# A graph layer and a selective scan in one kernel: the front of a chunk packed into steps 7 to 14, and the products of a chunk split over two rounds

### Which function is being tuned?

```python
h = relu(layernorm(x))
x = x + relu(adj @ (item_feat @ W_item.T + b_item) + h @ W_user.T + b_user)      # layer 0

h = relu(layernorm(x))
h = relu(adj @ h @ gcn_w + gcn_b)                                                # layer 1
h = layernorm(h) * ln_g + ln_b
xc, z = split(h @ w_in, 2)                       # 256 channels each
u = silu(causal_conv4(xc) + conv_b)
dbc = u @ w_xp                                   # dt (8), B (16), C (16)
dt = softplus(dbc[:, :8] @ w_dt + b_dt)
for each node l, in order:                       # state: 256 x 16
    state = exp(dt[l] * A) * state + dt[l] * B[l] * u[l]
    y[l] = state @ C[l]
x = x + ((y + u * D_skip) * silu(z)) @ w_out
```

### Which lines change?

TensorE makes 51 of the 78 tiles of chunk a in steps 6 to 15 of a round and the other 27, with the rest of 16 rows, in steps 0 to 5 of the next, in which the chunk is f. `STEP_TILES` says how many tiles stand in each step ahead of the front's products, behind them, and at the end. The front of chunk f moves: ScalarE's copy of the sum from step 0 to step 7, gcn on TensorE from step 1 to 6, centre and var to step 7, the convolution from step 6 to 9, the x projection from 8 to 10, the dt product from 10 to 11; ScalarE's front lies in steps 7 to 13. The products of z, the gate and the skip term move out of the front's round to steps 0 to 2 of the round in which the chunk is scanned. On SyncE the loads of the groups follow the new order of use. Matmuls and element operations are the same in number and size.

```diff
@@ -36,10 +36,15 @@
 
 
 FRONT_ACT = ["h", "square", "lnvar", "rstd", "norm", "tail_hi", "tail_lo", "norm_hi", "u0", "u1",
-             "skip0", "skip1", "b_rows", "dbc_hi", "raw0", "abs0", "raw1", "abs1", "dexp", "one_e", "dln", "w_less_1",
-             "gate0", "gate1"]
+             "b_rows", "dbc_hi", "raw0", "abs0", "raw1", "abs1", "dexp", "one_e", "dln", "w_less_1",
+             "skip0", "skip1", "gate0", "gate1"]
 FRONT_DVE = ["scaled", "norm_lo", "dbc_lo", "dt_sum", "dt", "dtu"]
-LAST_FRONT = {5: "norm_lo", 13: "dt_sum", 14: "dtu"}
+LAST_FRONT = {13: "dt_sum", 14: "dtu"}
+TURN = 6
+STEP_TILES = [(5, 0, 0), (0, 4, 0), (5, 0, 0), (5, 0, 0), (0, 4, 0), (4, 0, 0),
+              (1, 4, 0), (0, 2, 3), (5, 0, 0), (4, 0, 0), (2, 1, 0), (4, 1, 0), (6, 0, 0), (6, 0, 0), (6, 0, 0), (6, 0, 0)]
+HEAD = sum(sum(k) for k in STEP_TILES[TURN:])
+HEAD_GROUPS = HEAD // GT
 FRONT_PE = ["gcn", "centre", "var", "xc0", "xc1", "dbc", "dt0", "dt1", "z0", "z1"]
 
 
@@ -398,17 +403,19 @@
                                  ).then_inc(out_stored, 16)
 
             def one_round(a, f, s, t, par):
-                for g in range(NG):
+                if t is not None:
+                    load_x1(t, par)
+                if f is not None:
+                    for g in range(HEAD_GROUPS, NG):
+                        load_adj(1, f, g, par)
+                for g in range(HEAD_GROUPS):
                     if a is not None:
                         load_adj(1, a, g, 1 - par)
-                    if t is not None and g == 2:
-                        load_x1(t, par)
-                    if t is not None and g == 18:
+                    if t is not None and g == 7:
                         store_out(t, par)
-                    if f is None and s is None and t is None and g == 16:
-
-                        store_x1(NC - 1)
-                        sp.wait_ge(x1_stored, (NC + 1) * 16)
+                if f is None and s is None and t is None:
+                    store_x1(NC - 1)
+                    sp.wait_ge(x1_stored, (NC + 1) * 16)
 
             rounds(one_round)
             sp.wait_ge(out_stored, (NC + 1) * 16)
@@ -689,28 +696,43 @@
                     keep_state(*((t, NS - 1) if n == 0 else (s, n - 1)))
                     if n % 2 == 1:
                         load_b(*scan_index(s, f, n + 3))
+                    if s is not None and n == 0:
+                        w = width(s)
+                        for h in range(HALF):
+
+                            if s >= 2:
+                                act.wait_ge(projected, s - 1)
+                            nc.scalar.activation(ysum[1 - par][:, h, 0:w], u[1 - par][:, h, 0:w], ACT.Identity,
+                                                 scale=skip_c[:, h:h + 1]).then_inc(front_act, 1)
+                    if s is not None and n == 2:
+                        w = width(s)
+                        for h in range(HALF):
+                            act.wait_ge(front_pe, pe_at(s, f"z{h}"))
+                            if s >= 2:
+                                act.wait_ge(gated, 2 * (s - 1))
+                            nc.scalar.activation(gate[1 - par][:, h, 0:w], misc[h][:, 0:w],
+                                                 ACT.Silu).then_inc(front_act, 1)
+                        nc.scalar.preload_act_table_set(EXP_LN)
                     if f is None:
                         continue
                     w = width(f)
-                    if n == 0:
+                    if n == 7:
 
                         if f >= 1:
                             act.wait_ge(front_dve, dve_at(f - 1, "dt_sum"))
                         keep_acc(f, f + NC, par, g_s).then_inc(acc_read, 1)
-                    if n == 1:
                         act.wait_ge(front_pe, pe_at(f, "gcn"))
                         nc.scalar.activation(h_s[:, 0:w], misc[0][:, 0:w], ACT.Relu,
                                              bias=gcn_b_c[:, :]).then_inc(front_act, 1)
-                    if n == 2:
+                    if n == 8:
                         act.wait_ge(front_pe, pe_at(f, "centre"))
                         nc.scalar.activation(g_s[:, 0:w], misc[1][:, 0:w], ACT.Square).then_inc(front_act, 1)
-                    if n == 3:
                         act.wait_ge(front_pe, pe_at(f, "var"))
                         nc.scalar.activation(g_s[:, 0:w], misc[0][:, 0:w], ACT.Ln,
                                              bias=eps_c[:, :]).then_inc(front_act, 1)
                         act.wait_ge(front_act, act_at(f, "lnvar"))
                         nc.scalar.activation(g_s[:, 0:w], g_s[:, 0:w], ACT.Exp, scale=-0.5).then_inc(front_act, 1)
-                    if n == 5:
+                    if n == 9:
                         act.wait_ge(front_dve, dve_at(f, "scaled"))
                         nc.scalar.activation(h_s[:, 0:w], h_s[:, 0:w], ACT.Identity, bias=ln_b_c[:, :],
                                              scale=ln_g_c[:, :]).then_inc(front_act, 1)
@@ -726,21 +748,13 @@
                                                      scale=0.0).then_inc(front_act, 1)
                         act.wait_ge(front_act, act_at(f, "tail_lo"))
                         nc.scalar.activation(norm_hi[:, PAST:PAST + w], h_s[:, 0:w], ACT.Copy).then_inc(front_act, 1)
-                    if n == 7:
+                    if n == 10:
                         for h in range(HALF):
                             act.wait_ge(front_pe, pe_at(f, f"xc{h}"))
                             nc.scalar.activation(u[par][:, h, 0:w], misc[h][:, 0:w], ACT.Silu,
                                                  bias=conv_b_c[:, h:h + 1]).then_inc(front_act, 1)
                         nc.scalar.preload_act_table_set(EXP_LN)
-                    if n == 8:
-                        act.wait_ge(front_act, act_at(f, "u1"))
-                        for h in range(HALF):
-
-                            if f >= 2:
-                                act.wait_ge(projected, f - 1)
-                            nc.scalar.activation(ysum[par][:, h, 0:w], u[par][:, h, 0:w], ACT.Identity,
-                                                 scale=skip_c[:, h:h + 1]).then_inc(front_act, 1)
-                    if n == 9:
+                    if n == 11:
                         act.wait_ge(front_pe, pe_at(f, "dbc"))
 
                         if f >= 1:
@@ -764,6 +778,7 @@
                                 act.wait_ge(front_dve, dve_at(f - 1, "dt"))
                             nc.scalar.activation(ta[:, h, 0:w], bank_[:, 0:w], ACT.Abs,
                                                  bias=b_dt_c[:, h:h + 1]).then_inc(front_act, 1)
+                    if n == 13:
                         act.wait_ge(front_act, act_at(f, "abs1"))
                         nc.scalar.activation(ta[:, :, 0:w], ta[:, :, 0:w], ACT.Exp, scale=-1.0).then_inc(front_act, 1)
                         act.wait_ge(front_act, act_at(f, "dexp"))
@@ -772,13 +787,6 @@
                         nc.scalar.activation(gh[:, :, 0:w], tb[:, :, 0:w], ACT.Ln).then_inc(front_act, 1)
                         act.wait_ge(front_act, act_at(f, "dln"))
                         nc.scalar.activation(tb[:, :, 0:w], tb[:, :, 0:w], ACT.Copy, bias=-1.0).then_inc(front_act, 1)
-                    if n == 13:
-                        for h in range(HALF):
-                            act.wait_ge(front_pe, pe_at(f, f"z{h}"))
-                            if f >= 2:
-                                act.wait_ge(gated, 2 * (f - 1))
-                            nc.scalar.activation(gate[par][:, h, 0:w], misc[h][:, 0:w], ACT.Silu).then_inc(front_act, 1)
-                        nc.scalar.preload_act_table_set(EXP_LN)
                     if n == STEPS - 1:
                         decays(f, 0, par)
 
@@ -975,6 +983,11 @@
                     return
                 for n in range(STEPS):
                     scans(s, n)
+                    if f is not None and n == 9:
+                        w = width(f)
+                        dve.wait_ge(front_act, act_at(f, "norm_hi"))
+                        nc.vector.tensor_tensor(norm_lo[:, PAST:PAST + w], h_s[:, 0:w],
+                                                norm_hi[:, PAST:PAST + w].bitcast(F32), ALU.subtract).then_inc(front_dve, 1)
                     if n + 1 < NS:
                         drives(s, n + 1, 1 - par)
                     else:
@@ -992,15 +1005,11 @@
                     if f is None:
                         continue
                     w = width(f)
-                    if n == 4:
+                    if n == 8:
                         dve.wait_ge(front_act, act_at(f, "rstd"))
                         nc.vector.tensor_tensor(h_s[:, 0:w], misc[1][:, 0:w], g_s[:, 0:w],
                                                 ALU.mult).then_inc(front_dve, 1)
-                    if n == 5:
-                        dve.wait_ge(front_act, act_at(f, "norm_hi"))
-                        nc.vector.tensor_tensor(norm_lo[:, PAST:PAST + w], h_s[:, 0:w],
```

(68 more changed lines are left out.)

### Where does the old version spend its time?

The page is one execution under the profiler, slowest core; times in us unless marked ns, Lnnn a source line. Parts: engine busy times, 40 slices in busy tenths (PEclk is TensorE's granted clock), DMA queues, the critical chain, the costliest instruction groups (busy, mean ns, idle before and its releaser), DMA issues. The chain is left out here.

```text
span 2982.4 us, 29454 instructions
## 1 busy us (share of the span) xinstructions
PE 2851.6 (96%) x9913; PEld 1792.5 (60%) x9913; DVE 2570.8 (86%) x2366; ACT 1812.5 (61%) x2449; POOL 891.9 (30%) x453
## 2 busy tenths in 40 slices
PE   8999999999999999999999999999999999999842
PEld 7788878878887887444555455445554554455521
DVE  7888888888888884049999999999999999999998
ACT  6888888878888885145555455555554555455543
POOL 5100000000000001015445454454544555545554
PEclk9999999999999999999999999999999999999955
DMA  9999999999999999788888888888888888888511
GB/s 341 356 360 361 369 364 359 369 372 356 365 369 362 361 367 328 287 292 295 297 294 293 292 295 292 312 297 297 289 295 289 300 293 309 299 296 275 182 57 38
DMA packets 232333, 911.50 MB, mean 306 GB/s; under 512 B 22131, under 2 KB 84533, under 8 KB 231669
## 3 DMA queue, kind: packets, MB, share of 16 engines
q1 hardware_dynamic: 206708, 825.81, 76.4%
q10 hardware_dynamic: 24704, 82.57, 8.1%
q0 software_dynamic: 768, 1.23, 0.1%
HBM read 898.65 MB, written 10.88 MB: 305 GB/s over the span
## 5 line engine op out<-in xcount | busy, mean ns | idle before, releaser
L1084 PE MATMUL acc<-adjb,node_h 128*128 128x512 f32 (+1 forms) x3120 | 1354.3, 582 | 0.0
L867 DVE TENSOR_TENSOR adj_lo<-adjb,adj_hi 128x1536 fp32r<-128x1536 f32 (+1 forms) x520 | 888.6, 1729 | 186.1 <-ACT adj_hi L578 183.9
L1084 PEld LDWEIGHTS acc<-adjb,node_h 128*128 128x128 f32 x3120 | 591.2, 190 | 660.8 <-issue 644.7
L475 POOL TENSOR_TENSOR ysum<-ysum,weighted 128x1024 f32<-128x1024 f32 (+1 forms) x320 | 738.3, 2307 | 745.1 <-DVE weighted L950 591.2
L578 ACT ACTIVATE adj_hi<-adjb 128x1536 fp32r<-128x1536 f32 (+1 forms) x520 | 745.4, 1451 | 188.2 <-PE acc L1077 115.8
L935 DVE TENSOR_TENSOR_SCAN hist<-decay,state,drive 128x512 f32<-128x512 f32 (+1 forms) x640 | 766.9, 1240 | 2.6 <-ACT decay L636 0.2
L1075 PE MATMUL acc<-adj_hi,item_lo 128*128 128x512 f32 (+1 forms) x1560 | 614.0, 394 | 4.9 <-DVE adj_lo L867 4.6
L1076 PE MATMUL acc<-adj_lo,item_hi 128*128 128x512 f32 (+1 forms) x1560 | 611.0, 392 | 0.0
L636 ACT ACTIVATE decay<-dt,Aneg_c 128x512 f32<-128x512 f32 (+1 forms) x640 | 418.6, 702 | 313.4 <-DVE hist L935 241.1
L1077 PE MATMUL acc<-adj_hi,item_hi 128*128 128x512 f32 (+1 forms) x1560 | 601.3, 385 | 0.0
L919 DVE TENSOR_TENSOR drive<-dtu,b_rep 128x1024 f32<-128x1024 f32 (+1 forms) x320 | 388.3, 1214 | 35.0 <-DVE hist L935 1.4
(11 more groups left out here) (135 smaller groups left out, 1811.5 us busy)
## 6 DMA issues: line engine op xcount, KB each, us to landing
adjb<-in_adj_main SPq DMA_DIRECT2D x988, 768.0 KB, 6.1
b_rep<-b_dram ACTq DMA_DIRECT2D x152, 512.0 KB, 5.7
adjb<-in_adj_last SPq DMA_DIRECT2D x52, 408.0 KB, 4.8
x_in<-in_x SPq DMA_DIRECT2D x19, 256.0 KB, 6.6
x_dram<-x_s SPq DMA_DIRECT2D x19, 256.0 KB, 6.7
x_in<-x_dram SPq DMA_DIRECT2D x19, 256.0 KB, 7.2
out_rows<-x_in SPq DMA_DIRECT2D x19, 256.0 KB, 5.7
node_h<-in_featT SPq DMA_DIRECT2D x3, 1280.0 KB, 9.0
```

The source lines that it names most:

```text
L475: nc.gpsimd.tensor_tensor(y, y, weighted[m % 2][:, :, 0:w], ALU.add).then_inc(summed, 1)
L867: nc.vector.tensor_tensor(adj_lo[:, slot, :, 0:w], adjb[:, slot, :, 0:w], adj_hi[:, k % SPLIT, :, 0:w].bitcast(F32), ALU.subtract).then_in ...
L1084: ins = nc.tensor.matmul(acc[par][:, 0:w], node_h[:, cols], adjb[:, slot, j, 0:w], start=(t == 0), stop=False)
```

### How fast was the old version?

| | |
|---|---|
| time, median of 3 runs | 2985.31 us (2984.86 to 2985.37) |
| time of the profiled execution | 2984.21 us |
| its span | 2982.4 us |
| mean granted TensorE clock | 0.976 |
| busy over the span: PE, DVE, ACT, POOL | 96%, 86%, 61%, 30% |
| first and last scan (start) | 1299.8 us, 2971.7 us |
| ACT decay, one half (L636), mean | 702 ns |
| ACT state (L666), mean | 190 ns |
| ACT copy of the sum (L562), mean | 587 ns |
| ACT b_s (L748), mean | 580 ns |

### Did it help?

Change in run time: +2.0%.

| | before | after |
|---|---|---|
| time, median | 2985.09 us | 3046.07 us (3043.95 to 3047.71) |
| ratio, 95% interval | | 1.0204 (1.0186 to 1.0222) |
| span of the profiled execution | 2982.4 us | 3042.9 us |
| first `weighted` of the scan | 1315.15 us | 1289.99 us |
| period of a full round | 85.35 us | 90.57 us |

The kernel became slower by 61 us. The period is the mean distance between VectorE's additions to `x_in` from 1403 to 2762 us (before: 1425 to 2791 us). It grew by 5.2 us.

The account below looks back on a forecast made before the run. The prediction took TensorE (85.0 us a round) and VectorE (83.2 us plus about 1.5 of waits) as both nearly full. It summed 2985 - 23 for the earlier start + 43 for longer rounds = 3005 us, range 2968 to 3020.

Parts of the forecast that it names:

- The earlier start: Before the scan: 27 tiles of chunk 1 move behind its start, at 0.86 us each, 23 us earlier.
- The closed chain: Front, VectorE's step 6 to dbc_parts: gcn after 4.8 us, then 28.0 us; VectorE waits 3.8 us instead of 1.2.
- The growth of the period: Full rounds: from about 85.1 to 87.3 to 87.9 us, 17 rounds x 2.2 to 2.8 = 37 to 48 us.
- the middle of the forecast, 87.6 us: Period of a full round after the change, forecast as 87.3 to 87.9 us.
- VectorE's work of 83.2 us: VectorE per round: 16 steps of 4.82 us and seven front operations make 83.2 us, besides waits of about 1.5.
- The wait for dln: VectorE at step 13, where ScalarE follows the same late chain: perhaps 0.5 us more waiting.
- The way to the other side: If the front's chain fits its steps, the period stays at TensorE's 85.1 us: 2985 - 23 = 2962 us; faster 0.22.

### Why was the prediction right in direction and wrong in size?

The change split the products of a chunk over two rounds and packed its front into steps 7 to 14. The measured time went from 2985 to 3046 us. The prediction was 3005 us with a range of 2968 to 3020; slower was right, and the time lies outside the range.

**The main cause.** In the changed kernel TensorE's gcn (the first product of the front) stands in step 6, but ScalarE copies the sum that gcn reads in step 7, behind the scan of step 6, the decays and the state. TensorE idles 2.8 us there in each full round, comes back at half its clock, and everything down to `dbc_parts` (the result of the x projection, of which VectorE makes the low part) is late. VectorE, nearly full before, has to wait for it. With this copy alone moved from step 7 to 6 the kernel took 2974.65 us, 71 us less; with the copy left in place and three tiles of `adj` put ahead of gcn, 2974.50 us. And the kernel before, with nothing packed and only the copy and the relu behind it put one step later, so that the copy is one step behind gcn, took 3041.43 us, 57 us more. There the clock stayed at 1.00 in most rounds, and VectorE waited mostly for `c_all` (2.6 us a round), which the late TensorE spreads late.

**The earlier start (predicted 23 us).** Twenty-seven tiles leave the stretch before the scan can begin. VectorE's first `weighted` came at 1289.99 instead of 1315.15 us, 25.2 us earlier. Right.

**The closed chain (predicted: gcn 4.8 us into step 6, 28.0 us to the end of the x projection, a wait of 3.8 us for `dbc_parts`, 3 us of idle TensorE).** Measured in a middle round 4.4, 29.7, 3.5 and 2.8 us, and 30.7 instead of 29.7 in the round after it. The path was right. The terms named for gcn's start (scan 2.45, decays 1.3, state 0.2, copy 0.6) add up to 4.55 us and not to 4.8, close to the measured 4.4. The 28.0 us hold at full clock: with the wait filled by matmuls this chain took 28.1 us, and the other 1.7 to 2.7 us are the slow clock. That the wait for `dbc_parts` still came out near the forecast is partly luck: the chain was later than forecast, but so was VectorE, which had already waited 1.6 us for the scaling of the layer norm and 0.7 for `c_all`.

**The growth of the period (predicted 2.2 to 2.8 us) is the step that failed.** It was 5.2 us, 85.35 to 90.57, over 17 full rounds 89 us instead of 37 to 48. Two terms were missing from the sum: the work behind the wait was priced at full clock, and the overlap of VectorE with GpSimd was put at nothing.

- The clock. The sum priced TensorE's idle 2.8 us as time only and all work behind it at full rate. In one middle round the granted clock was 0.50 from 2042.5 to 2044.4 us and back at 1.00 by 2046 us; in the next it was 0.50 from 2131.2 to 2137.8 us. gcn took 1.87 us instead of 0.86 in every full round, VectorE waited 1.6 us more for the scaling of the layer norm, and the mean clock of the rounds fell from 1.00 to 0.97. With three matmuls that nobody reads put into the wait, and gcn starting at the same 4.44 us of step 6, the clock stayed at 1.00, the period was 88.49 us and the time 3013.6: 2.1 us a round, 32 us in all. The Trainium skill, "TensorE: Matmul & The Clock Gate", says under "The HAM clock gate" that an idle TensorE is put to half its rate and returns to the full one only when busy again; the trace agrees (0.50 behind the wait, 1.00 again after 3.4 or 6.8 us). Not every wait does it: in the kernel before with the late copy the same 2.54 us of idling left the clock at 1.00 in ten of 16 rounds.
- The collision with GpSimd, 0.9 us a round. GpSimd makes `ta` (tb - ta, a part of the softplus of dt) in two halves. The first half waits for a front operation of ScalarE that now comes late in step 13, so GpSimd's next addition to `ysum` runs into VectorE's `drive`, which takes 2.17 us instead of 1.23. With both halves moved to step 14, so that the two no longer overlap, the drive took 1.23 us. That kernel was slower, 3054.92 us, as VectorE then waited 1.6 us for `ta` instead of 0.3; its period of 90.95 us is the 90.57 less 0.9 and plus 1.3. The Trainium skill, "SBUF — State Buffer", section "SBUF: two separate sides", has a rule for this: a VectorE operation with both inputs in SBUF and a GpSimd operation that reads SBUF take one port pair in turn, and whichever comes second is blocked. The trace agrees: the drive, with both inputs in SBUF, ends 1.1 us after the add-up (2089.99 and 2088.90 us), nearly its 1.23 us alone. The scans, whose `drive` operand lies in PSUM, take 2.44 us a pair with the same add-up beside them.

With both added, the middle of the forecast, 87.6 us, becomes 87.6 + 2.1 + 0.9 = 90.6 us, the measured period. That it fits to 0.1 us is partly luck: the 87.6 hold some 0.25 us for a wait for dln that didn't show and 0.3 us too much for `dbc_parts`, and they lack 0.4 us for `c_all`, which VectorE waited for even with the clock at 1.00. VectorE's work of 83.2 us is also 0.2 us above the terms named for it (16 x 4.82, 4 x 0.6, 3 x 1.15).

**The wait for dln (the logarithm in the softplus of dt, in step 13; predicted perhaps 0.5 us).** It didn't show; VectorE was itself late by then.

**The way to the other side (2962 us, if the front's chain fits).** It nearly exists: one step earlier for the copy gives 2974.65 us. What keeps it from 2962 is the remaining period of 86.2 us: the next ScalarE operation of the chain, the square of the layer norm in step 8, ties TensorE's next product (var, in step 7) to VectorE in the same manner, and VectorE waits 1.7 us for `dbc_parts` instead of 1.1. The collision stays too, 0.9 us. No run took either away from the kernel of 2974.65 us.

### What carries over to other kernels?

When a stage is moved in an interleaved schedule, compare for each hand-over the scan (or other pacing operation) that the producer stands behind with the point at which the consumer arrives: a producer one step number behind its consumer cost 57 us here even in the kernel before, and in the consumer's own step it cost nothing (2984.81 us). In a kernel where two engines are both nearly full, a wait of one is not slack of the other; follow the chain from the late hand-over back to the engine that paces it. If a wait on TensorE can't be avoided, put tiles that are due anyway into it, and count with the lower clock for the work behind an idle stretch (2.1 us a round here).

### What did the runs show of the hardware?

- In all 16 rounds in which TensorE idled for 2.8 us it then worked at a granted clock of 0.50. The clock was at that level for 3.4 us in eight of them and 6.8 us in the other eight, and the rounds mostly took 89.9 and 91.0 us. Three extra float32 matmuls (2.7 us) in the gap kept it at 1.00 and made the kernel 32 us faster. In the kernel before with the late copy, idle stretches of 2.5 us were followed by 0.50 in six of 16 rounds, and the mean clock was 0.99.
- VectorE's `drive` (two inputs in SBUF) took 2.17 us with a GpSimd add of 2.35 us running 1.1 us into it, and 1.23 us without; `weighted`, with one input in PSUM, took 1.21 us beside a GpSimd subtraction, and a pair of scans, with `drive` in PSUM, 2.44 us beside a GpSimd add.
